# Last attention three scores ahead, keys folded into one weight, GpSimd's drive in seven of sixteen states

### What is the reference?

```python
x = L0_attn_a_hidden_states
x = x + _L0_attn_a_ref(_layernorm(x, axis=-1), ...)   # the scan
x = x + _L0_ffn_ref(_layernorm(x, axis=-1), ...)
x = x + _L0_attn_b_ref(_layernorm(x, axis=-1), ...)   # the attention
x = x + _L0_ffn_ref(_layernorm(x, axis=-1), ...)
...
# the scan, at each token t, after xz = rmsnorm(x) @ W_in, a causal convolution and silu
dA = jnp.exp(d_t[..., None] * A)
h = dA * h + (d_t * u_t)[..., None] * B_t[:, None, :]
y = jnp.einsum('ben,bn->be', h, C_t)
...
y = y * _silu(z)
out = jnp.einsum('ble,ed->bld', y, W_out)
...
# the attention
scores = jnp.einsum('bie,bje->bij', q, k) / sqrt_d
attn = jax.nn.softmax(scores, axis=1)
return jnp.einsum('bij,bie->bje', attn, v)
...
# the feed-forward block
hidden = jnp.einsum('bsd,df->bsf', x, W1) + b1
q = _quantum_transform(hidden, quantum_phases, quantum_weights_real, quantum_weights_imag)
act = jax.nn.relu(q)
return jnp.einsum('bsf,fd->bsd', act, W2) + b2
```

### What was edited?

It has these parts. GpSimd drives the second half in states 3, 5, ... 15 of each chunk (7 of 16), and `b_rows` holds 7 rows, loaded in two pieces. The transposes of `turn 1` are issued before the first state's side work, and silu of z is split by chunk, its second half put into the feed-forward block. One weight W_q W_k^T, with the scale of the softmax in it, is made once beside scan 0, so that scores are taken straight against the normed input; the queries' projection is gone. The negated maximum comes out of the reduction itself. The bias b2 is added by a bf16 matmul of three parts instead of a float32 one. The first projection of scan 1 (numbered 2 in the kernel's title) is read from PSUM by VectorE three states earlier. The last attention keeps three tiles of scores ahead over four buffers of probabilities, and its last tile is interleaved with the feed-forward block that follows. Small constants move into buffers that are free at the time. The diff is cut to its core.

```diff
-    + [("b3_high", 0), ("b3_rest", 0), ("b3_mid", 0), ("b3_low", 0), ("du", 0)]
+    + [("b3_high", 0), ("b3_rest", 0), ("b3_mid", 0), ("b3_low", 0), ("du", 0), ("turn", 1)]
...
-    [("turn", 1), ("turned", 1), ("z", 0, 0), ("z", 0, 1), ("x1", 0, 0)],
+    [("turned", 1), ("z", 0, 0), ("z", 0, 1), ("x1", 0, 0)],
...
-    outs("z", 1) + [("silu", 1), ("root", 4), ("coef", 0)],
-    [("xdb", 1), ("turn", 2), ("xn", 1, 6, 8)],
+    [("silu", 1), ("root", 4), ("coef", 0)],
+    outs("z", 1) + [("xdb", 1), ("turn", 2), ("xn", 1, 6, 8)],
...
-    [("x", 2, 1, 1), ("x1", 1, 0)],
-    [("x_out", 2, 1), ("x", 3, 0, 0)],
-    [("x", 3, 0, 1), ("x1", 1, 2)],
+    [("x", 2, 1, 1), ("w_turn", 0), ("x1", 1, 0)],
+    [("x_out", 2, 1), ("x", 3, 0, 0), ("split_b2", 0)],
+    [("x", 3, 0, 1), ("w_turned", 0), ("w_fold", 0), ("x1", 1, 2)],
-    [("x", 3, 1, 0)],
+    [("x", 3, 1, 0), ("w_folded", 0)],
...
+AHEAD = 3
-FIXED = {("out", 2): SIDE + 2, ("half", 4): SIDE + 2, ("half", 10): DA}
+FIXED = {("half", 4): SIDE + 2, ("half", 10): DA}
+POOL_STATES = tuple(range(NPT - 1, NST, 2))
+B_FIRST = 2
...
-        b_rows = sb("b_rows", [P, NST // NPT, CH])
+        b_rows = sb("b_rows", [P, len(POOL_STATES), CH])
...
                     if g == (NST // 2 - 1 if q else 1):
                         if q:
-                            sp.wait_ge(pool_dbu_ready, NST // NPT * q)
-                        src = bc_dram[b, NPT - 1:NST:NPT, c * CH:(c + 1) * CH].partition_broadcast(P)
-                        sp.dma_start(b_rows[:, :, :], src).then_inc(b_loaded, 16)
+                            sp.wait_ge(pool_dbu_ready, len(POOL_STATES) * q)
+                        src = bc_dram[b, NPT - 1:NPT + 2 * B_FIRST - 2:2, c * CH:(c + 1) * CH].partition_broadcast(P)
+                        sp.dma_start(b_rows[:, 0:B_FIRST, :], src).then_inc(b_loaded, 16)
+                    if g == (NST // 2 - 1 if q else 2):
+                        src = bc_dram[b, NPT - 1 + 2 * B_FIRST:NST:2, c * CH:(c + 1) * CH].partition_broadcast(P)
+                        sp.dma_start(b_rows[:, B_FIRST:, :], src).then_inc(b_rest_loaded, 16)
...
-                if r == 1:
+                if i * NPT + r + 2 in POOL_STATES:
                     b, c = q // NCH, q % NCH
-                    pool.wait_ge(b_loaded, 16 * (q + 1))
+                    row = POOL_STATES.index(i * NPT + r + 2)
+                    pool.wait_ge(b_loaded if row < B_FIRST else b_rest_loaded, 16 * (q + 1))
                     pool.wait_ge(du_ready, q + 1)
-                    g.tensor_tensor(dbu[:, SLOTS - 1, :], b_rows[:, i, :], du[:, b, 1, c * CH:(c + 1) * CH], ALU.mult)\
+                    g.tensor_tensor(dbu[:, SLOTS - 1, :], b_rows[:, row, :], du[:, b, 1, c * CH:(c + 1) * CH], ALU.mult)\
                         .then_inc(pool_dbu_ready, 1)
...
+            def split_b2():
+
+                pool.wait_ge(late_w_loaded, 16 * N_LATE)
+                mid, low = slice(B_ROWS[1], P), slice(LOW_ROWS, P)
+                chain.link(g.tensor_copy(b2_3[:, :], b2_sb[:, :]))
+                chain.link(g.tensor_tensor(b2_sb[mid, :], b2_sb[mid, :], b2_3[mid, :], ALU.subtract))
+                chain.link(g.tensor_copy(b2_3[mid, :], b2_sb[mid, :]))
+                g.tensor_tensor(b2_3[low, :], b2_sb[low, :], b2_3[low, :], ALU.subtract).then_inc(b2_split, 1)
+                pool.wait_ge(b2_split, 1)
...
+                if name == "w_turned":
+                    w = FIRST["w_turn", k]
+                    act.wait_ge(side_filled, w + 1)
+                    s.copy(flat(wqkT_sb[:, :, :]), ps[:, BANK[w], 0:2 * D]).then_inc(side_copied, 1)
+                elif name == "w_folded":
+                    w = FIRST["w_fold", k]
+                    act.wait_ge(side_filled, w + 1)
+                    s.activation(wm_sb[:, :], ps[:, BANK[w], 0:D], ACT.Identity, scale=QK).then_inc(side_copied, 1)
...
-                        act.wait_ge(side_copied, DONE["z1", 1])
-                        s.activation(zs[:, b, :, :], zs[:, b, :, :], ACT.Silu).then_inc(z_ready, 1)
+                        act.wait_ge(side_copied, DONE["z1", 0])
+                        s.activation(zs[:, b, :, cols(0)], zs[:, b, :, cols(0)], ACT.Silu).then_inc(z_ready, 1)
...
+            def probabilities1(j):
+                probabilities(TILES + j, j % 4, 2 * (j % 2), 4 if j >= 4 else 0)
+
+            def pT_copy1(j):
+                pT_copy(TILES + j, j % 2, 4, None, 2)
+
+            probabilities1(0)
+            kv_copy(1, 1, 0)
+            kv_copy(1, 1, 1)
+            probabilities1(1)
+            for j in range(TILES - 1):
+                pT_copy1(j)
+                if j == 0:
+                    probabilities1(2)
+                if j + AHEAD < TILES:
+                    probabilities1(j + AHEAD)
+                if j == 5:
+                    half_turned(10)
+                    silu_sin_tables()
 
             def aside(n):
+                if n == 1:
+                    pT_copy1(TILES - 1)
+                elif n == 4:
                     half_turned(11)
...
-                    if (r, h) == (NPT - 1, 1):
+                    if i * NPT + r in POOL_STATES and h == 1:
                         continue
...
-                    if (r, h) == (NPT - 1, 1):
-                        dve.wait_ge(pool_dbu_ready, NST // NPT * q + i + 1)
+                    if i * NPT + r in POOL_STATES and h == 1:
+                        dve.wait_ge(pool_dbu_ready, len(POOL_STATES) * q + POOL_STATES.index(i * NPT + r) + 1)
...
-                dve.wait_ge(z_ready, b + 1)
+                dve.wait_ge(z_ready, min(q + 1, NCH + 1))
...
+                if q == NCH:
+                    dve.wait_ge(y_projected, 1)
+                    src = ps[:, SIDE + 2, :]
+                elif q % NCH:
...
-            def row_max(J, par, bank):
+            def row_max(J, bank):
                 dve.wait_ge(scores_ready, J + 1)
-                v_.tensor_reduce(mx[:, par:par + 1], flat(ps[:, bank:bank + 2, :]), AX_X, ALU.max).then_inc(mx_ready, 1)
-                dve.wait_ge(mx_ready, J + 1)
-                v_.tensor_scalar(negm[:, par:par + 1], mx[:, par:par + 1], -QK, None, ALU.mult).then_inc(negm_ready, 1)
-
-            def invert_sum(J, par, reuse):
+                v_.tensor_reduce(negm[:, col(J)], flat(ps[:, bank:bank + 2, :]), AX_X, ALU.max, negate=True).then_inc(mx_ready, 1)
+
+            def invert_sum(J):
                 dve.wait_ge(probs_ready, J + 1)
-                if reuse:
-                    dve.wait_ge(attn_added, J - reuse + 1)
-                v_.reciprocal(rinv[:, par:par + 1], rsum[:, par:par + 1]).then_inc(rinv_ready, 1)
-
-            def add_attention(J, par, bank):
+                v_.reciprocal(rinv[:, col(J)], rsum[:, col(J)]).then_inc(rinv_ready, 1)
+
+            def add_attention(J, bank):
                 dve.wait_ge(rinv_ready, J + 1)
                 dve.wait_ge(attn_out, J + 1)
                 xs = flat(x_tok[:, bass.ds(J, 1), :])
-                v_.scalar_tensor_tensor(xs, ps[:, bank, 0:D], rinv[:, par:par + 1], xs, ALU.mult, ALU.add).then_inc(attn_added, 1)
+                v_.scalar_tensor_tensor(xs, ps[:, bank, 0:D], rinv[:, col(J)], xs, ALU.mult, ALU.add).then_inc(attn_added, 1)
...
-                if m == 24:
+                if m == PROJECT + 1:
                     add_mamba(NCH)
...
+            def turned(j):
+
+                J = TILES + j
                 dve.wait_ge(pT_in_psum, J * 2 + 2)
                 dve.wait_ge(attn_out, J - 1)
-                v_.tensor_copy(flat(pT[:, par, 4:8, :]), ps[:, 5, :]).then_inc(pT_high, 1)
-                invert_sum(J, par, 2)
-
-            for par in range(2):
-                row_max(TILES + par, par, 2 * par)
-            for i in range(0, TILES // 2 - 1):
-                for par in range(2):
-                    J = i * 2 + (TILES + par)
-                    turned(J, par)
-                    row_max(J + 2, par, 2 * par)
-                    add_attention(J, par, 6 + par)
-                    if J == TILES + HT - 1:
-                        dve.wait_ge(attn_added, TILES + HT)
-                        half_norm(10, (0,))
-                    elif J == TILES + HT:
-                        half_norm(10, (1, 2))
-            for par in range(2):
-                turned(2 * TILES - 2 + par, par)
-            for par in range(2):
-                add_attention(2 * TILES - 2 + par, par, 6 + par)
-
-            dve.wait_ge(attn_added, 2 * TILES)
+                v_.tensor_copy(flat(pT[:, 1, j % 2, 4:8, :]), ps[:, 5, :]).then_inc(pT_high, 1)
+                invert_sum(J)
+
+            def row_max1(j):
+                row_max(TILES + j, 2 * (j % 2))
+
+            def add_attention1(j):
+                add_attention(TILES + j, 6 + j % 2)
+
+            for j in range(AHEAD):
+                row_max1(j)
+            for j in range(TILES - 1):
+                turned(j)
+                if j + AHEAD < TILES:
+                    row_max1(j + AHEAD)
+                if j < TILES - 2:
```

(141 more changed lines are left out.)

125 lines of the change are left out of this document (53 added, 72 removed).

### Where does the old version spend its time?

How to read it: one execution, slowest core, us unless ns; L and a number is a source line. 1 busy time by engine, 2 the same in 40 slices (tenths; PEclk the granted TensorE clock), 3 DMA queues, 4 the chain that set the end, 5 groups by cost and what they waited for, 6 DMA issues and landing times. The chain is left out here.

```text
span 428.0 us, 4876 instructions
## 1 busy us (share of the span) xinstructions
PE 364.5 (85%) x1401; PEld 209.2 (49%) x1414; DVE 364.2 (85%) x647; ACT 259.2 (61%) x458; POOL 229.0 (53%) x227
## 2 busy tenths in 40 slices
PE   2849979989898996869899879978798998899895
PEld 1324434433433444544355436535466766578673
DVE  5879978989899977799999999999987996457485
ACT  2446799557667675657656635435585785433683
POOL 6227857777589951259977847786941410002000
PEclk9959989999999997899999999999999999999999
DMA  6464413336033151001212250000000000000001
GB/s 170 113 158 136 148 49 105 118 133 144 2 118 129 55 150 54 1 0 59 90 49 100 78 119 1 2 1 0 2 1 0 26 0 2 25 0 2 2 0 49
DMA packets 18170, 25.54 MB, mean 60 GB/s; under 512 B 2336, under 2 KB 7264, under 8 KB 18144
## 3 DMA queue, kind: packets, MB, share of 16 engines
q1 hardware_dynamic: 18144, 25.23, 19.8%
HBM read 23.92 MB, written 1.31 MB: 59 GB/s over the span
## 5 line engine op out<-in xcount | busy, mean ns | idle before, releaser
L528 POOL TENSOR_TENSOR prod<-hs,c_all 128x512 f32<-128x512 f32 x128 | 162.1, 1293 | 60.4 <-DVE hs L1008 36.2
L1413 PE MATMUL ps<-prod,ident 128*128 128x512 f32 x256 | 124.1, 604 | 9.5 <-DVE dbu L991 4.3
L695 ACT ACTIVATE ps<-delta,a_sb 128x512 f32<-128x512 f32 x128 | 87.7, 690 | 63.8 <-DVE hs L1008 62.4
L1008 DVE TENSOR_TENSOR_SCAN hs<-ps,state,dbu 128x512 f32<-128x512 f32 x64 | 78.3, 1264 | 3.1 <-issue 2.8
L1008 DVE TENSOR_TENSOR_SCAN hs<-ps,dbu 128x512 f32<-128x512 f32 x64 | 74.2, 1202 | 6.6 <-ACT ps L695 4.2
L489 POOL TENSOR_TENSOR rstd<-var_eps,minus_half 128x4 f32<-128x4 f32 (+1 forms) x15 | 17.0, 1134 | 112.7 <-DVE var_eps L874 104.7
L991 DVE TENSOR_TENSOR dbu<-ps,du 128x512 f32<-128x512 f32 x112 | 71.8, 676 | 3.1 <-PE ps L1407 2.0
L1413 PEld LDWEIGHTS ps<-prod,ident 128*128 128x128 f32 x256 | 48.2, 194 | 53.0 <-issue 35.7
L1483 PEld LDWEIGHTS ps<-w_sb,u 128*128 128x128 f32 x256 | 32.7, 194 | 22.5 <-DVE u L1078 16.7
L1483 PE MATMUL ps<-w_sb,u 128*128 128x128 f32 x256 | 35.6, 283 | 8.6 <-DVE u L1078 8.4
L1466 PE MATMUL ps<-xnT,w_sb 128*128 128x512 f32 x64 | 38.0, 688 | 3.5 <-DVE u L1072 2.6
(11 more groups left out here) (137 smaller groups left out, 487.4 us busy)
## 6 DMA issues: line engine op xcount, KB each, us to landing
c_all<-bc_scratch SPq DMA_DIRECT2D x32, 512.0 KB, 3.8
b_rows<-bc_scratch SPq DMA_DIRECT2D x4, 1024.0 KB, 8.6
out_dram<-x_tok SPq DMA_DIRECT2D x4, 256.0 KB, 2.3
x_tok<-ttn_a_hidden_states_dram SPq DMA_DIRECT2D x2, 256.0 KB, 2.9
hs<-in_L_attn_a_conv_w_dram SPq DMA_DIRECT2D x1, 512.0 KB, 4.6
x_tok<-ttn_a_hidden_states_dram SPq DMA_DIRECT2D x1, 512.0 KB, 4.3
w_sb<-in_L_ffn_W_dram SPq DMA_DIRECT2D x2, 256.0 KB, 3.8
win_sb<-in_L_attn_a_W_in_dram SPq DMA_DIRECT2D x1, 256.0 KB, 3.0
```

The source lines that it names most:

```text
L528: g.tensor_tensor(prod[:, sl, :], hs[:, sl, :], c_row, ALU.mult).then_inc(prod_ready, 1)
L695: s.activation(ps[:, DA + h, :], delta[:, b, h, c * CH:(c + 1) * CH], ACT.Exp, scale=a_sb[:, h, bass.ds(i * NPT + r, 1)]).then_inc(dA_read ...
L1008: v_.tensor_tensor_scan(hs[:, sl, :], ps[:, DA + h, :], dbu[:, sl, :], initial, ALU.mult, ALU.add)\
L1413: mm(ps[:, YY + h, :], ident[:, :], prod[:, (2 * r + h) % SLOTS, :], start=is0(i) and r == 0, stop=True, skip_group_check=True).then_inc(y ...
```

### How long did it take before?

| stretch (us) | what runs | PE | DVE | ACT | POOL | clock |
|---|---|---|---|---|---|---|
| 20 to 30 | first states of scan 0 | 3.34 | 9.13 | 3.99 | 2.49 | 0.68 |
| 70 to 100 | scan 0 | 28.56 | 27.16 | 19.43 | 21.86 | 1.00 |
| 190 to 220 | scan 1 | 26.87 | 29.93 | 20.39 | 27.77 | 1.00 |
| 280 to 300 | scan 1 with attention | 15.92 | 19.63 | 8.86 | 14.76 | 1.00 |
| 340 to 360 | feed-forward, four groups | 18.32 | 17.87 | 14.63 | 2.18 | 1.00 |
| 360 to 380 | last attention | 18.02 | 9.89 | 9.08 | 0.00 | 1.00 |
| 380 to 400 | last attention | 19.78 | 11.92 | 9.15 | 3.16 | 1.00 |
| 410 to 428 | last feed-forward | 12.70 | 12.17 | 9.85 | 0.00 | 0.95 |
| whole span | | 364.5 | 364.2 | 259.2 | 229.0 | 0.974 |

### Did it help?

The kernel now needs 2.4% less time.

The changed kernel took 419.45 us (median of 4 runs, 418.49 to 421.29) against 429.53 us (429.48 to 429.59) before: a ratio of 0.9763, 95% interval 0.9734 to 0.9791. That is 10.1 us faster; the spans of the two profiled executions, 428.0 and 417.4 us, are 10.6 us apart. I had predicted 412.7 us, from 408.5 to 418.5, so the direction was right and the gain was 0.6 of the forecast 16.8 us.

A forecast was written before the change was run, and what follows sets the result against it. VectorE was taken to bound both scans, TensorE the last attention, a ScalarE and VectorE chain the last feed-forward block; 7 + 2.3 + 1.5 + 5.5 + 0.5 = 16.8 us gave 412.7 us, between 408.5 and 418.5 us.

The forecast's parts named there:

- 7 us for the drives: Both scans: 12 drives of 0.678 us leave VectorE, 8.1 us, of which 7 us was counted as gain.
- 3.1 us against some 4 us: Scans: GpSimd's two products and average drives cost 3.1 us a state, VectorE needs some 4 us, so most gain stays.
- The prediction's way to the slower side: GpSimd holds VectorE's scan back in driven states and the last attention gains nothing: 431 us; chance of slower 0.03.
- 28 states at 0.6 us: Scans, slower case: GpSimd holds VectorE's scan back by 0.6 us at each of the 28 driven states.
- the 5.5 us of the last attention: Tail: gaps covered, queries' projections gone, last tile's addition and norm overlapped, 5.5 us; the slower case has no attention gain.
- the 3.3 us before the last attention's eighth tile: Last attention: TensorE stood 3.3 us, from 394.07 to 397.37 us; three scores ahead should cover it.
- 6.0 were predicted: Four feed-forward groups, last attention, and last addition to the end: a gain of 6.0 us for these three stages together.
- The bf16 matmul for the bias: The bf16 bias was held to be worth perhaps 0.5 us.
- The second scan was forecast to gain 5.8 us: Scan of sequence 1: a predicted gain of 5.8 us, with drives moved, negations gone and a faster addition.
- negations and the addition from PSUM: Scan 1: eight negations go, some 1.5 us; the addition falls from 1.559 to about 0.7 us, 0.8 us; together 2.3.
- The transposes moved ahead of the first state's work: Start of the first scan: VectorE's 1.60 us wait before a scan should go, worth 1.5 us.

### Why was the prediction right in direction and 6.8 us off in size?

**The main cause of the measured outcome.** The 10.1 us (10.6 us in the traces) come mostly from the second scan (5.4 us of trace span, by fewer drives, no negations and a faster addition on the engine that limits it) and from the feed-forward blocks and the last attention (3.9 us together). Another 1.5 us or so are TensorE's granted clock in the first scan, which fell in some traces and not in others, the changed kernel's variants among both (see below), and are not counted to the change. The gain stayed below the forecast mainly because the drives moved to GpSimd bring nothing in the first scan: with three states of each chunk given back to VectorE, that scan ended at 150.98 us instead of 151.55, and only the second scan got longer, by 2.7 us. The 12 drives are worth 2.2 us of the trace, where I had counted 7.

**What failed: 7 us for the drives, on the ground of "3.1 us against some 4 us".** I had said that VectorE bounds both scans, and compared GpSimd's load of 3.1 us a state with the 4 us that VectorE needed for a state on average. Both figures were wrong. VectorE's 4 us held its waits and side work; in undisturbed states its scans follow each other at 3.54 us, and at 2.95 us where GpSimd drives, for example 118.63 and 122.18, then 131.58 and 134.53 us in the kernel before. And GpSimd has more than products and drives: at the end of the first scan it also makes delta times u (2.4 us) and, some states ahead, one inverse root and four normalised tiles (1.0 and 1.75 us). Over the second chunk it had next to no slack: one more multiplication of 1.27 us near the end delayed the last scan by 1.31 us, and two multiplications fewer made the chunk 1.09 us shorter although VectorE had two more. Even near the start of the chunk only 0.6 us of 1.27 could be hidden. For the most part GpSimd does not hold back VectorE directly: the late product delays TensorE, TensorE's side matmul delays a copy of ScalarE, and the decay stands behind the copy. In the first chunk the limit is another engine: TensorE works there without a wait from 56.85 to 91.08 us, and its stretch took the same time, 35.6 us, with seven driven states and with four.

The prediction's way to the slower side named a scan held back by GpSimd in driven states, but gave it to the small chance instead of the sum. Its terms do not add up either: 412.7 us, 28 states at 0.6 us and the 5.5 us of the last attention make 435.0 us and not 431.

**What failed: the 3.3 us before the last attention's eighth tile.** I read the distance between two TensorE pieces of the chain of waits as time in which TensorE stood. The chain had only gone over to VectorE and ScalarE there. TensorE's own timeline in the kernel before:

```profile
393.90 1.95 PE L1534 MATMUL ps<-ebuf,delta 128*128 128x128 f32 x16
395.68 1.04 PE L1525 MATMUL ps<-ident,zs 128*128 128x128 f32 x8
396.55 0.60 PE L1325 MATMUL ps<-ident,xn 128*128 128x128 f32 x4
397.37 1.06 PE L1525 MATMUL ps<-ident,zs 128*128 128x128 f32 x8 [0.22 <-ACT delta L761]
```

It waited for 0.22 us. At its first tile it had waited for 1.99 us, where I had assumed about 1. From its first scores to its last addition this attention took 41.03 us before and 40.80 us after, since both are TensorE's work at 4.37 us a tile. The third tile of scores ahead does count in the new order: with two ahead the attention took 42.83 us, though 0.77 of the 2.03 us more are a wait for a copy behind transposes that this order puts later. The new order has one more up-projection in this stage (0.98 us) and puts its last tile into the feed-forward block, and that block became 2.2 us shorter. With the 1.6 us of the four feed-forward groups, whose two query projections of 0.86 us each went away, the stretch gained 3.9 us where 6.0 were predicted. The bf16 matmul for the bias, counted at 0.5 us, takes 0.38 us where the float32 pair took 1.02 us, but no run put it back alone, so its share of the 3.9 us is open.

**What was right, by size too.** The second scan was forecast to gain 5.8 us and gained 5.4. In it the drives gave 2.7 us of 3.5, and the rest, negations and the addition from PSUM, 2.8 us of 2.3 (124.49 us before, 121.73 in the changed kernel with the drives in four states again); no run parts these 2.8 us into their causes. GpSimd's idle time before its products in this scan was 24.9 us and is 12.9 us, so there it had slack to give.

**What was mis-sized or missed in the first scan.** The transposes moved ahead of the first state's work were put at 1.5 us. They bring the second state's scans forward by 1.7 us, but with them alone put back only 0.7 us was lost for good. Not in the sum at all was the silu of z in two pieces. Before, ScalarE did it in one of 1.89 us, behind two copies of z, and VectorE stood for 2.38 us; from the seventh to the eighth state's scans took 8.36 us and takes 6.02 us:

```profile
51.97 2.34 DVE L1008 TENSOR_TENSOR_SCAN hs<-ps,dbu 128x512 f32<-128x512 f32 x2 [0.74 <-ACT ps L695]
...
60.33 2.34 DVE L1008 TENSOR_TENSOR_SCAN hs<-ps,dbu 128x512 f32<-128x512 f32 x2 [2.38 <-issue]
```

In the changed kernel the same two:

```profile
50.80 2.34 DVE L1043 TENSOR_TENSOR_SCAN hs<-ps,dbu 128x512 f32<-128x512 f32 x2 [1.17 <-ACT ps L726]
...
56.82 2.34 DVE L1043 TENSOR_TENSOR_SCAN hs<-ps,dbu 128x512 f32<-128x512 f32 x2
```

These 2.3 us did not last. VectorE came 3.5 us earlier to the eighth state, but TensorE, which sets the pace from there to the second chunk, resumed its work only 1.15 us earlier, at 56.85 instead of 58.00 us. In the kernel before:

```profile
58.00 0.61 PE L1407 MATMUL ps<-b,bsel 128*128 128x512 bf16 x1 [2.63 <-DVE dbu L991]
58.41 3.20 PE L1413 MATMUL ps<-prod,ident 128*128 128x512 f32 x4
...
94.98 0.39 PE L1407 MATMUL ps<-b,bsel 128*128 128x512 bf16 x1 [1.38 <-DVE dbu L991]
```

It shows no wait between the last two lines, just as the changed kernel shows none up to its own at 92.46 us. Its four product matmuls took 3.20 us where the changed kernel's took 1.88, since the granted clock was 0.50 from 58 to 60 us and 0.74 to 62, against 1.00. From the restart to the group behind the products 3.44 us passed (58.00 to 61.44) against 1.95 us (56.85 to 58.80), so the clock's part is an estimated 1.5 us.

So the first scan's 1.8 us are made up of a gain of 1.15 us at TensorE's restart (the transposes are 0.7 of them) and 1.5 us of clock, less 0.7 us lost in the second chunk, where GpSimd is late, and about 0.1 us of further work of TensorE in its stretch. At like clock the change gained about 0.3 us in this scan, by this estimate.

**What stays open.** No run put the silu back into one piece, so whether its split helps when the clock stays up is not shown, nor where the other 0.4 us of TensorE's earlier restart come from. The 0.6 us lost in the first feed-forward stage are within what the clock does there, below.

### What carries over to other kernels?

Before moving work to a second engine, add up all that this engine does in the tightest stretch, side work too, and hold it against the first engine's undisturbed period, not against its average with waits. Ask for each stretch which engine works without a wait: time won on another one does not last. Before a difference between two traces is called a gain, compare the granted clock at that place in both. A distance between two pieces of one engine on the chain of waits is no idle time of that engine; its own timeline with its waits says whether it stood. And one added operation on the helper engine, once late and once early, measures its slack.

### What did the runs show of the hardware that was not expected?

**An addition with two operands in SBUF waits for GpSimd's product.** In the first scan VectorE adds the projection to the tokens from two SBUF tiles. It took 0.85 us before and 1.52 us after the change; here the kernel before, VectorE then GpSimd:

```profile
128.09 0.85 DVE L1045 TENSOR_TENSOR x_tok<-y,x_tok 128x512 f32<-128x512 f32 x1
```

```profile
127.13 2.95 POOL L528 TENSOR_TENSOR prod<-hs,c_all 128x512 f32<-128x512 f32 x2 [1.10 <-DMA c_all<-bc_scratch]
```

And the changed one:

```profile
124.39 1.52 DVE L1083 TENSOR_TENSOR x_tok<-y,x_tok 128x512 f32<-128x512 f32 x1
```

```profile
124.09 2.95 POOL L536 TENSOR_TENSOR prod<-hs,c_all 128x512 f32<-128x512 f32 x2
```

The first product of each pair, at 1.27 us, ends by this estimate at 128.40 and 125.36 us, and the addition ends 0.54 and 0.55 us after that in both. The pair of products takes 2.95 us, where 2.50 us is usual. So the two engines took turns, and the drives added to GpSimd cost 0.67 us here only by moving its product to just before the addition. With the drives in four states again the addition took 0.85 us once more. The 1.559 us of the second scan before the change fit too: that addition ran from 283.41 to 284.97 us, and the first product beside it, from 283.14 us, ended by the same estimate at 284.41. The Trainium skill, in "SBUF — State Buffer" under "Who interferes with whom", says that a VectorE instruction with two SBUF inputs contends with a GpSimd instruction that reads SBUF, that the shared ports are an exclusive lock, and that the issue order decides who blocks. The rows above agree with it: the first product, which started first, took its usual 1.27 us in the changed kernel, and the addition was not done until 0.54 to 0.56 us after it in all three cases.

**TensorE's clock falls in places that differ from run to run.** At about 24 us TensorE is nearly idle in both kernels (busy for 0.49 of the 4 us from 24 to 28 us in the changed one), and from 28 to 32 us its granted clock is 0.50 before and 0.53 after, near the lower level of 1.2 GHz. At the silu of the first scan it stood for 2.6 to 2.7 us in all eight traces, and what came then differed. The clock stayed at 1.00 in four of them: the changed kernel, the drives in four states, one multiplication more late, two tiles ahead. It fell to between 0.50 and 0.57 in four: the kernel before, two late drives given back, one multiplication more early, the transposes put back. There the same four product matmuls took 3.13 to 3.20 us in place of 1.88, and the second chunk of the three changed ones began 1.6 to 2.4 us later, with 0.7 of the 2.4 us from the transposes. From 165 to 176 us the clock was 0.69 to 0.72 in all traces and from 176 to 187 us 0.69 to 1.00, and that stage, left the same by all experiments, took between 34.4 and 36.6 us. This is more than most of the parts of the change are worth, so stages are compared in the trace, with the clock beside them.
